# First expert stage: the order of gate products on TensorE and of the gates' exponential on ScalarE

**Trace summary.** One profiled execution on the slowest core, in us unless ns is written; L12 is line 12 of the kernel. 1 busy time (PEld: TensorE's weight loads), 2 busy tenths in 40 slices (PEclk: granted clock), 3 DMA queues, 4 the chain that ended last, 5 costly groups with the idle time before them and its releaser, 6 DMA issues. The chain is left out here.

```text
span 4156.0 us, 63485 instructions
## 1 busy us (share of the span) xinstructions
PE 3653.7 (88%) x20652; PEld 2039.9 (49%) x20652; DVE 2105.0 (51%) x5202; ACT 2305.8 (55%) x6447; POOL 626.6 (15%) x885
## 2 busy tenths in 40 slices
PE   2579899999999998998989899998798899888998
PEld 1257533333333334663457633333477777774444
DVE  1357644444444443553457644444466666664444
ACT  0057645444544455664557655665477777774443
POOL 4611000000000000002311000000333333330000
PEclk8689999999999999998999999999899999999999
DMA  8810000000000000110000000000000000000000
GB/s 231 233 59 0 1 1 0 0 0 0 0 0 0 0 0 8 23 24 6 0 0 0 0 1 0 0 0 0 1 1 0 0 0 0 0 0 6 17 18 20
DMA packets 66593, 67.77 MB, mean 16 GB/s; under 512 B 47444, under 2 KB 62036, under 8 KB 66260
## 3 DMA queue, kind: packets, MB, share of 16 engines
q1 hardware_dynamic: 53078, 33.00, 3.4%
q0 software_dynamic: 6144, 20.98, 1.9%
q10 hardware_dynamic: 7296, 12.85, 1.1%
HBM read 54.22 MB, written 6.29 MB: 15 GB/s over the span
## 5 line engine op out<-in xcount | busy, mean ns | idle before, releaser
L1018 ACT ACTIVATE f_hid<-psum 128x384 f32<-128x384 f32 x1024 | 425.1, 493 | 390.9 <-PE psum L921 389.7
L1100 DVE TENSOR_TENSOR f_xg<-psum,f_xa 128x384 f32<-128x384 f32 x512 | 285.0, 557 | 462.7 <-PE psum L909 458.3
L935 PE MATMUL psum<-f_hid,weights_b_sbuf 128*64 128x384 f32 x2048 | 416.5, 485 | 0.0
L921 PE MATMUL psum<-f_xg,f_folded 64*128 64x384 f32 x2048 | 400.6, 510 | 0.0
L2453 POOL TENSOR_SCALAR a_query_b<-a_query,weights_c_sbuf 128x384 f32<-128x384 f32 x256 | 314.0, 1244 | 488.9 <-DVE a_query L2362 488.9
L2328 ACT ACTIVATE a_prob<-psum,a_peak 128x192 f32<-128x192 f32 x768 | 312.3, 446 | 13.5 <-DVE a_peak L2407 13.5
L2204 PE MATMUL psum<-a_key,a_query_b 128*128 128x192 f32 x1536 | 279.5, 332 | 6.5 <-issue 6.2
L921 PEld LDWEIGHTS psum<-f_xg,f_folded 64*128 64x128 f32 x2048 | 176.7, 186 | 196.8 <-issue 128.6
L2204 PEld LDWEIGHTS psum<-a_key,a_query_b 128*128 128x128 f32 x1536 | 252.9, 191 | 41.2 <-issue 24.5
L909 PE MATMUL psum<-f_parts_t,f_pick 96*64 96x384 bf16 x1024 | 180.7, 349 | 67.1 <-DVE f_xg L1100 57.5
L909 PEld LDWEIGHTS psum<-f_parts_t,f_pick 96*64 96x64 bf16 x1024 | 57.0, 106 | 360.2 <-DVE f_xg L1100 213.7
(11 more groups left out here) (292 smaller groups left out, 7340.6 us busy)
## 6 DMA issues: line engine op xcount, KB each, us to landing
emb_image<-images ACTq DMA_DIRECT2D x8, 1568.0 KB, 20.2
emb_image<-images SPq DMA_DIRECT2D x8, 1568.0 KB, 16.8
a_z<-a_o SPq DMA_DIRECT2D x256, 24.0 KB
weights_c_sbuf<-pack_c SPq DMA_DIRECT2D x1, 4415.0 KB, 13.4
out<-f_tokens SPq DMA_DIRECT2D x64, 64.0 KB, 1.7
weights_b_sbuf<-pack_b SPq DMA_DIRECT2D x1, 2498.5 KB, 13.2
emb_gathered<-neighbours,emb_index POOLq DMA_INDIRECT x128, 7.2
out<-f_tokens SPq DMA_DIRECT2D x64, 32.0 KB, 1.9
```

What stands on the lines that cost most here:

```text
L921: nc.tensor.matmul(chip.psum[:, 2 * (e % 2) + b, 0:QN], folded[half, e * F0:(e + 1) * F0], xg[half, e % ring, :], start=True, stop=True).t ...
L935: last = nc.tensor.matmul(chip.psum[64 * b:64 * b + 64, 4, 0:QN], op["f0_w2"][:, e * D:(e + 1) * D], hid[:, e % ring, b, :], start=False, ...
L1018: last = nc.scalar.activation(hid[:, e % ring, b, :], chip.psum[:, 2 * (e % 2) + b, 0:QN], ACT.Relu)
L1100: nc.vector.tensor_tensor(xg[:, e % ring, :], chip.psum[:, 5, 0:QN], xa[:, u, :], ALU.mult).then_inc(xg_ready[e], 1)
```

**Starting point.**

- median of 3 runs: 4156.46 us
- profiled execution: its own time, its span: 4157.77 us, 4156.0 us
- first expert stage: first and last start of line 1018: 516.9 us, 1602.8 us
- 650 to 1500 us: TensorE busy: 797.71 of 850 us
- 650 to 1500 us: VectorE busy: 402.58 us
- 650 to 1500 us: ScalarE busy: 421.49 us
- 650 to 1500 us: granted clock of TensorE: 1.00

**Computes.**

```python
def _L0_ffn_ref(x, gate_w, gate_b, w1, b1, w2, b2, gamma, beta):
    ...
    gate_logits = x @ gate_w + gate_b
    topk_vals, topk_idx = jax.lax.top_k(gate_logits, K)          # K = 2 of E = 16
    topk_w = jax.nn.softmax(topk_vals, axis=-1)
    h = jax.nn.relu(jnp.einsum('bsh,ehf->bsef', x, w1) + b1)
    expert_out = jnp.einsum('bsef,efh->bseh', h, w2) + b2
    sel = jnp.take_along_axis(expert_out, topk_idx[:, :, :, None], axis=2)
    moe = jnp.sum(topk_w[..., None] * sel, axis=2)
    y = x + moe
    ...
```

**Modification.** TensorE: the second gate product of each pair goes from between the two output products to behind both. ScalarE: the exponential goes from the head of pair 5 to between the relus of experts 8 and 9 in pair 4, which is ahead of expert 9's two relus. VectorE: between the difference of the two best logits and the wait for the exponential, one multiplication of an expert is placed, so the later ones stand one place further up in the chain of gates.

```diff
-def gates_of_two(chip, dve, step, wait, experts, w, gap_ready, ratio_ready, gates_ready, it, groups=12):
+def gates_of_two(chip, dve, step, wait, experts, w, gap_ready, ratio_ready, gates_ready, it, groups=12,
+                 between=None):
...
     nc.vector.tensor_tensor(w["gap"][:, :], w["best2"][:, :], w["best1"][:, :], ALU.subtract).then_inc(gap_ready, 1)
+    if between:
+        between()
     dve.wait_ge(ratio_ready, it + 1)
...
                         output(1 - u, q - 1, E0 - 2)
-                    spread_ahead(u, q, 2 * g + 4, more)
                     if g:
                         output(u, q, 2 * g - 1)
                     elif not at_start(q):
                         output(1 - u, q - 1, E0 - 1)
+                    spread_ahead(u, q, 2 * g + 4, more)
                     if g == 0 and more:
                         norm.average(pe, 1 - u, q + 1)
...
-                    if g == 5 and more:
-                        exponentiate(q + 1)
                     if g == 6 and more:
                         keep_gates(1 - u, q + 1)
                     keep_hidden(q, 2 * g)
...
+                    if g == 4 and more:
+                        exponentiate(q + 1)
                     keep_hidden(q, 2 * g + 1)
...
-                gates_of_two(chip, dve, step, wait, E0, work, gap_ready, ratio_ready, gates_ready, q, 6)
+                gates_of_two(chip, dve, step, wait, E0, work, gap_ready, ratio_ready, gates_ready, q, 6, between)
```

**Predicted.** The prediction took TensorE to bound this stage: at most 68 us of its idle time goes, 14 us comes back, net 54 us, giving 4102 us, 8 times in 10 between 4085 and 4128 us.

**Effect.** The edit saved 2.2% of the run time.

The kernel after takes 4062.95 us (median of 6 runs, 4060.93 to 4073.55), the one before, timed beside it, 4156.1 us. The ratio is 0.9781, 95% interval 0.9768 to 0.9794: 93 us or 2.2% faster.

A forecast was written before the change was run, and what follows sets the result against it.

The forecast's parts named there:

- the long wait: Pair 4: VectorE waits 1.87 us for the exponential, TensorE 1.52 us for expert 12's gate product; the change removes it.
- what comes back: At TensorE's turn of the gates' parts: a new wait of 0.45 us per quad, 31 times, 14 us.
- the small waits: Other second gate products of pairs, waiting for the first one's multiplication: 0.6 us per quad, removed by the change.
- the exponential's earlier place: ScalarE's exponential, two relus earlier, runs near 1047.0; named first among the remedies for the stall.
- The other side: Three later gate products each hold VectorE's chain 0.8 us longer; parts near 1054.8, kernel about 4197 us; chance of slower 0.05.

**Why the prediction was right in kind and too small in size.**

**Main cause.** One PSUM bank passes between TensorE and VectorE. TensorE spreads an expert's gate into it (the gate product), VectorE multiplies it with the input, and only then may the next gate product start; each of the 8 pairs of experts that a quad of four images goes through has two. The kernel became 93 us faster because TensorE, which bounds this stage, no longer waits in 32 quads for VectorE's multiplication between the two. About half is one long wait per quad, in pair 4, where VectorE stood still for ScalarE's exponential. VectorE works out the gates of the next quad in a chain of small operations, which waits there for the exponential before it comes to the multiplication of expert 11. With that multiplication placed ahead of the wait (and the exponential earlier) alone, pair 4 fell from 4.94 to 3.43 us, and the kernel took 4109.23 us where the one before, timed beside it, took 4157.56 us. The other half is 0.20 to 0.30 us in each of five other pairs and 0.20 us in pair 4 once more, by the second output product that now stands between the gate products; with that order alone the kernel took 4099.24 us.

**Right: faster, and by which mechanism.** The forecast read the long wait off the timeline of before (VectorE 1.87 us idle for the exponential, TensorE 1.52 us for the gate product behind it) and took it as gone. It went: 1.51 us per quad in pair 4 by the chain alone.

**Right, in part by luck: what comes back.** TensorE turns the result of the chain, the gates in three bf16 parts, at the end of pair 5. The forecast put a new wait of 0.45 us per quad there, since expert 13's multiplication now stands inside VectorE's chain. Measured: 0.41 us, in every quad; without the early multiplication, and the rest of the change kept, no idle time showed there. But both moments came earlier than forecast, counted from pair 4's start: the parts at 6.79 us, not 7.27, and TensorE at 6.53 us, not 6.82. The 0.41 us also holds 0.15 us from the end of the parts to the start of the turn, which the forecast did not count.

**Wrong: the size of the small waits.** The forecast let the small waits of the other pairs be 0.6 us per quad and the whole gain at most 68 us, because it took TensorE's recorded idle time as the ceiling. That step failed. The net gain was 2.94 us per quad; with the new wait of 0.41 us, 3.35 us went, and without the 1.51 us of the chain 1.84 us, where the forecast had 0.6 us. The missing 1.24 us, 32 times, is 40 us; from 4102 to 4062.95 us it is 39 us. It was recorded as busy. The record of an output product is 0.81 us long whether the next matmul starts 0.65 or 0.82 us after it. In the same step the forecast set two output products (1.6 us by their records) against the 0.56 us of a multiplication, and not one output product against the whole way from one gate product to the next.

What shows it is the kernel before with the multiplication cut from 0.56 to 0.36 us (half of the columns left out): pair 7 fell from 3.43 to 3.24 us with no change of TensorE's order, and the kernel to 4109.35 us. The trace of before held the sum: 0.39 us from the gate product to the start of the multiplication, 0.56 us for it and 0.05 us to the next gate product are 1.00 us, against 0.83 us of matmuls between them. It held a control too: in pair 1 a further product already stood between the gate products, the output product handed over after 0.65 us. Moving the gate product behind one more brought this pair nothing: 5.39 us before and after.

The Trainium skill, "Perfetto Trace Analysis", section on identifying the most-contended engine, says that matmul busy time is a poor measure of how near the engine is to its limit because matmuls are pipelined. The trace agrees: 1.26 us per quad of the gain was time recorded as busy. The reason that the Trainium skill gives there, that pipelined instructions look smaller in the trace, does not fit the output product, whose record of 0.81 us is longer than its 0.65 us.

**Wrong in emphasis: the exponential.** The forecast named the exponential's earlier place first among the remedies. With it put back behind all four relus of pair 4, and the rest of the change kept, the kernel took 4064.16 us against 4062.95 us: no share that can be measured. The early multiplication, and the step placed with it, give VectorE 0.9 us of work just while the exponential is awaited. Without that multiplication, and with the exponential early, pair 4 took 3.54 us against 3.23 us.

**The other side.** The strongest case against, later gate products holding VectorE's chain 0.8 us each, did not come: the parts were ready 6.79 us after pair 4's start (1032.77 to 1039.56), against 7.20 us before (1045.18 to 1052.38). Its price also rested on a turn by about 1053.5; the row has it at 1053.83, so the same case would have cost some 10 us less than the 4197 us given for it:

```profile
1053.83 0.37 PE L896 MATMUL psum<-f_ident_b,f_parts 128*96 128x128 bf16 x3
```

**What to carry to other kernels.**

In this kernel an idle time near zero hid a wait of 0.17 us in pair 7. Where two engines pass one buffer to and fro, add up the round trip (start of the producer, consumer's wait and work, hand-over) and compare it with what the producer has to do meanwhile; an idle column of zero does not say that the round trip fits. Here the ceiling of the gain on TensorE could be read from start-to-start times of the same matmuls in an undisturbed place (pair 1, 0.65 us) and in a waiting one (pair 7, 0.82 us), and not from idle time. A wait of an engine that works in program order can be filled with other work or ended sooner; here the first sufficed and the second then brought nothing.

**What was not expected of the hardware.**

The row of the weight load (PEld) shows the wait that the matmul row hides. From 600 to 1500 us the loads of the gate product waited 178.8 us for VectorE before, where the matmul row put 48.6 us down to it; not all of it costs time, for from 600 to 1450 us after there are still 36.1 us on the loads and none on the matmuls. In pair 7 before, the second gate product's load began together with its matmul (both 1025.92), right behind the end of the multiplication; after, the load began 0.32 us before its matmul (1014.58 and 1014.90), while output products still ran by the record. The Trainium skill, "TensorE: Matmul & The Clock Gate", section "The mechanism", says that the engine pulls a weight load ahead of matmuls in flight when its rows or the background buffer allow it; the trace after agrees with that, and since the load's 96 rows lie within the 128 rows of the output products, it would be the second of the two cases.

In pair 7 the switch to the matmul of line 331 behind the pair costs about the same from either kind of product. From the output product to it went 0.75 us before (1026.11 to 1026.86), 0.10 us over the 0.65 us that an output product takes undisturbed; from the gate product to it 0.26 us after (1014.90 to 1015.16), 0.08 us over the 0.18 us that a gate product takes ahead of an output product (1013.42 to 1013.60). That fits the pair of 3.24 us in the kernel before with half a multiplication, against 3.23 us after: putting the output products side by side gave almost nothing of its own.
